# GRU, attention and experts on one core: scores ahead of the second attention, ScalarE's order, and the loads at the begin

## The chip, the cores and the metric

One core of a Trainium2 chip. The metric is the device time of one execution in microseconds, median of three. PE is TensorE, PEld its weight loads, ACT ScalarE, DVE VectorE, POOL GpSimd; SP issues most DMAs.

## What is computed

x is 32 sequences of 32 tokens of 256 channels. Cut to what matters:

```python
def cell(h, x):                       # 32 steps, one after the other
    gi, gh = x @ W_ih + b_ih, h @ W_hh + b_hh
    i_r, i_z, i_n = jnp.split(gi, 3, -1)
    h_r, h_z, h_n = jnp.split(gh, 3, -1)
    r, z = sigmoid(i_r + h_r), sigmoid(i_z + h_z)
    n = tanh(i_n + r * h_n)
    return (1 - z) * n + z * h
hs = scan(cell, cond, x)
q, k, v = heads(hs @ Wq.T), heads(hs @ Wk.T), heads(hs @ Wv.T)   # 32 heads of 64
q, k = rope(q), rope(k)
a = softmax(causal(q @ k.T / 8))
x = x + merge(a @ v) @ Wo.T + bo
y = causal_conv(x, cond) + b          # depthwise, 32 taps
# then 8 experts: silu(y @ w1) * (y @ w2) @ w3, the two best by router, weighed
x = x + experts(y)
```

With 32 tokens in a sequence, the local and the global heads of the reference are the same causal attention.

## The kernel before

Each engine has its own program in the kernel, and semaphores join them. Nothing is scheduled by a tool: the order of the calls in each engine's part is the order of its work.

**Begin and recurrence.** SP loads the gate biases, `wih`, the state weights `whh` (gates R, then N and Z), then the rows of x from step `X_FIRST` on; ACT's queue loads the start state and the first `X_FIRST` steps. PE runs `WARM` products on zeros (`keep_clock`), among them those that write the banks, then sums the biases (L535). ACT halves two gates' weights into `whh_half` (L826), converts the first two inputs (`x_now`, L808) and seeds the banks; the loop of 16 turns does two steps each. From turn `A_SPLIT` on ACT and POOL split the attention and expert weights (`arena`, loaded in two parts that are cut at `A_SPLIT_2`) in high and low f16 halves.

**Attention.** 8 groups of 4 heads. All products of projections are threefold (L469 to L471: high by low, low by high, high by high). For a group g and a half of the sequences: PE projects keys and queries (`project_qk`), DVE's `rotate` multiplies by sines and cosines (L1104, L1105), SP swaps the sine products between partition halves by DMA (`swap`, L410), POOL adds (`add_products`, L1417), ACT copies the keys into block-diagonal form (`spread_k`, L883), PE makes the scores (`score`, L604), DVE masks, shifts, normalizes and transposes (`softmax_front`, `softmax_back`), ACT takes the exponential (L906) and copies the transposed probabilities into block-diagonal form (`spread_p`, four copies of 32 partitions, L923). PE attends (`attend`, L628, opened by one product on zeros, L619), ACT and DVE split the result (`head_o` L911, `tail_o` L1142), PE projects it (`project_o`), DVE adds it to x2 (`add_o`, L1150). The weights of later groups are loaded by SP, `head_qk`, `head_v` and `head_w_o` on ACT make their high halves, POOL makes the low ones (`split_weights`, L1422 and L1424), and SP loads the next only when POOL is done.

**Order around the change.** The groups are worked in a pipeline: `group(g)` (g from 0 to 5, a hardware loop) does the second attention half of group g, all scores and the values of g + 1, and the key and query projections of g + 2; `last_groups(6)` does the rest. On PE a turn of the loop is

```python
attend(g, 1)
score(g + 1, 0)
project_o(g, HALF_FIRST)
project_qk(g + 2, 0, range(1))
```

and then scores (g+1, 1), the other projections, values, `attend(g + 1, 0)`. `project_qk(g + 2, 0, range(1))` overwrites banks that `project_o` has filled, so it waits until DVE has taken three of the four parts:

```python
pe.wait_ge(x2_updated, j * 4 + (pair - 1))
```

`score` waits for `k_spread` and `qk_rotated`, `attend` for `prob_spread` and, in its second half, for two `o_split`, `project_v` for `v_w_ready`, `project_o` for `o_w_ready` and `o_split`. DVE's turn begins with two `tail_o`, `rotate(g+1, 1, 1)`, two `tail_o`, `softmax_front(g+1, 0)`, four `add_o`. Ahead of the loop, each engine has the first group's work written out.

**After attention.** The convolution as products with spread weights (`conv_bd`, split by POOL's `split_conv`, spread by SP), then the experts in four quarters of the tokens.

Of the kernel before, what the change touches and what calls it, by code (L numbers as in the profile page):

```python
# [30 lines left out]
ACT = mybir.ActivationFunctionType  # L31
# [60 lines left out]
A_SPLIT, A_SPLIT_2, A_SPLIT_END = 3, 9, A_LOOPS - 2  # L92
# [3 lines left out]
X_FIRST = 4  # L96

R, N, Z = range(3)
WARM = 20
# [10 lines left out]
def block_kernel(nc: bass.Bass, x_t, h0, w_ih, w_hh, gate_bias, w_first, w_qk, w_v, w_o, bo, tables, w_conv, conv_b, out):  # L110
    ctx = ExitStack()
    with ctx:
# [6 lines left out]
        def sem(name):  # L119
            return ctx.enter_context(nc.semaphore(name))  # L120
# [152 lines left out]
        whh_loaded = [sem(f"whh_loaded{part}") for part in range(2)]  # L273
# [65 lines left out]
        prob_spread = sem("prob_spread")  # L339
        attended = sem("attended")  # L340
# [40 lines left out]
        def _(sp):  # L381
            sp.dma_start(bias_raw[:, :], gate_bias).then_inc(bias_loaded, 16)
            sp.dma_start(wih, w_ih).then_inc(wih_loaded, 16)
            sp.dma_start(whh[:, R], w_hh[:, R]).then_inc(whh_loaded[0], 16)
            sp.dma_start(whh[:, N:Z + 1], w_hh[:, N:Z + 1]).then_inc(whh_loaded[1], 16)
            sp.dma_start(xT[:, :, X_FIRST:STEPS, :], x_t[:, :, X_FIRST:STEPS, :]).then_inc(x_loaded, 16)

            sp.wait_ge(update_gates, 2)
            for part in range(2):
                cut = (A_SPLIT_2 - A_SPLIT) * SPLIT_STEP  # L390
                cols = slice(cut) if part == 0 else slice(cut, SPLIT_COLS)
                sp.dma_start(arena[:, cols], w_first[:, cols]).then_inc(first_loaded[part], 16)
# [73 lines left out]
        def _(pe):  # L466
# [65 lines left out]
            keep_clock(WARM - 5, ps_qk[:, 0, :])  # L532
            pe.wait_ge(ones_ready, CB)
            pe.wait_ge(bias_ready, 1)
            pe.matmul(ps_qk[:, 1, 0:4 * CW], ones16[:, :], bias16[:, :], start=True, stop=True).then_inc(bias_summed, 1)  # L535
            pe.wait_ge(wih_loaded, 16)
# [74 lines left out]
            def attend(g, half):  # L611

                pe.wait_ge(prob_spread, g * 2 + (half + 1))
                if half == 0:
                    pe.wait_ge(v_ready, g * 4 + 4)
                elif attended_in(g, half) is ps_o:
                    pe.wait_ge(o_split, g * 4 + 2)

                pe.matmul(attended_in(g, half)[0:HEAD_DIM, 0, 0:STEPS], warm[:, 0:HEAD_DIM], warm[:, 0:STEPS], start=True, stop=True,  # L619
                          skip_group_check=True)  # L620
                for hp in range(HP):
                    for tile in range(TILES_H):
                        for e in range(2):
                            head = 2 * hp + e
                            at = (hp * TILES_H + tile) * PAIR
                            for pair in range(2):
                                rows = slice(PAIR * pair, PAIR * (pair + 1))
                                mm = pe.matmul(attended_in(g, half)[HEAD_DIM * e:HEAD_DIM * (e + 1), pair, at:at + PAIR],  # L628
                                               v_s[rows, half * TILES_H + tile, head * HEAD_DIM:(head + 1) * HEAD_DIM],
                                               p_bd[rows, half, tile * PER_GROUP + head, :], start=True, stop=True,  # L630
                                               skip_group_check=True)
                mm.then_inc(attended, 2)
# [18 lines left out]
            def group(g):  # L651

                attend(g, 1)
                score(g + 1, 0)
                project_o(g, HALF_FIRST)
                project_qk(g + 2, 0, range(1))
                score(g + 1, 1)
                project_qk(g + 2, 0, range(1, 2))
                pe.wait_ge(v_w_ready, g + 1)
                project_v(g + 1)  # L660
                project_qk(g + 2, 1, range(1))
                attend(g + 1, 0)
                project_qk(g + 2, 1, range(1, 2))

            def last_groups(g):

                attend(g, 1)
                score(g + 1, 0)
                pe.wait_ge(x2_updated, g * 4 + 4)
                project_o(g, HALF_FIRST)  # L670
                pe.wait_ge(v_w_ready, g + 1)
                project_v(g + 1, range(1))
                score(g + 1, 1)
                project_v(g + 1, range(1, 4))
                attend(g + 1, 0)
                attend(g + 1, 1)
                project_o(g + 1, CHANNELS_FIRST)
# [117 lines left out]
        def _(act):  # L795
# [10 lines left out]
            act.wait_ge(x_first_loaded, 16)  # L806
            for u in range(2):
                nc.scalar.activation(x_now[:, u, :, :], xT[:, :, u, :], ACT.Copy, scale=STATE_SCALE).then_inc(x_ready, 1)  # L808
# [13 lines left out]

            act.wait_ge(none_kept, 1)
            for n, (part, gate) in enumerate(((0, R), (1, N))):
                act.wait_ge(whh_loaded[part], 16)
                last = nc.scalar.activation(whh_half[:, n], whh[:, gate].rearrange("p k c g -> p (k c g)"), ACT.Copy, scale=0.5)  # L826
            last.then_inc(kept_turned, 1)
# [28 lines left out]
            gru_steps(0, False)  # L856
            act.wait_ge(x_loaded, 16)
            with act.Fori(1, A_SPLIT) as i:
                gru_steps(i, False)
# [58 lines left out]
            def spread_p(g, half, blocks=range(TILE_B)):  # L918
# [5 lines left out]
                if b == TILE_B - 1:  # L924
                    last.then_inc(prob_spread, 1)

            def group(g):
                head_o(g, 0)
                head_o(g, 1)
                head_qk(g + 2, 0)  # L930
                spread_k(g + 1, 0)
# [10 lines left out]
                spread_p(g + 1, 1)  # L942

            def last_groups(g):
                head_o(g, 0)
                head_o(g, 1)
                spread_k(g + 1, 0)
                head_o(g, 2)
                head_o(g, 3)
                spread_k(g + 1, 1)  # L950
                head_v(g)
                head_w_o(g, WO_LAST_AT)
                exponent(g + 1, 0)
                spread_p(g + 1, 0, range(1))
                take_v(g + 1, range(1))
                spread_p(g + 1, 0, range(1, 2))
                take_v(g + 1, range(1, 2))
                exponent(g + 1, 1)
                spread_p(g + 1, 0, range(2, TILE_B))
                take_v(g + 1, range(2, 4))  # L960
                spread_p(g + 1, 1)
# [10 lines left out]
            take_v(0, range(3, 4))  # L972
            spread_p(0, 0, range(2, TILE_B))
            exponent(0, 1)
# [61 lines left out]
        def _(dve):  # L1036
# [18 lines left out]
            nc.vector.transpose(stateT[:, 1, :, :].rearrange("p e b -> p (e b)"), state[:, :]).then_inc(state_ready, 1)  # L1055

            def seed_cand(u):
                nc.vector.tensor_copy(gate_n(u), bias_s_n).then_inc(cand_seeded, 1)
# [3 lines left out]
            for u in range(2):  # L1062
                seed_cand(u)

# [105 lines left out]
            def last_groups(g):  # L1170
# [8 lines left out]
                softmax_back(g + 1, 1)  # L1179
                for n in range(4):  # L1180
                    tail_o(g + 1, n)
# [195 lines left out]
        def _(pool):  # L1377
# [88 lines left out]
            add_products(GROUPS - 1, 0, 1)  # L1466
            add_products(GROUPS - 1, 1, 0)
            add_products(GROUPS - 1, 1, 1)

            pool.wait_ge(qk_rotated, 4 * GROUPS)  # L1470
            split_all(raw_v, V_AT, 4 * (GROUPS - 2) + SPLITS + 1, v_w_ready)
            split_all(raw_o, WO_LAST_AT, 4 * (GROUPS - 2) + SPLITS + 2, o_w_ready)
# [92 lines left out]
```

## Time and profile before

| | before |
|---|---|
| median of 3 runs, us | 384.75 (383.89 to 386.73) |
| profiled execution, us | 384.09 |
| its span, us | 382.2 |
| mean granted clock of PE | 0.984 |
| PE busy | 357.4 us, 94% |
| DVE busy | 306.6 us, 80% |
| ACT busy | 228.8 us, 60% |
| POOL busy | 199.0 us, 52% |
| chain that ended last, PE's share | 75% |

Times in the profile count from the first instruction. The granted clock is in parts of 2.4 GHz. Matmuls overlap, so their durations are longer than their distance in time. The recurrence lies from 10 to 84 us, the attention from 82 to 303 us (the loop's six turns from 116 to 272 us), the convolution to 312 us, the experts to the end.

### The profile page before, as it was taken

The page shows a single profiled execution, that of the slowest core. Times are in us where ns is not written, and L with a number is a line of the kernel's source. Part 1 is how long each engine was busy: PE and PEld are TensorE (multiplying, and loading weights), DVE is VectorE, ACT ScalarE, POOL GpSimd, SP SyncE. Part 2 cuts the span into 40 slices and gives each one's busy share as a digit, 9 for nine tenths or more (in the row PEclk, how much of TensorE's full clock was granted, in tenths as well). Part 3 has the DMA queues.
Part 4 walks back from the last instruction along what each step waited for, and adds up shares of the span by engine and source line. Part 5 has one row for each costly group of instructions (what it writes and reads, how often), then busy time and mean ns, then how long its engine had stood idle before and what let it go on. Part 6 is the DMA issues. An engine that isn't in the chain of part 4 may idle for free.

```text
span 382.2 us, 19021 instructions
## 1 busy us (share of the span) xinstructions
PE 357.4 (94%) x8005; PEld 256.2 (67%) x8005; DVE 306.6 (80%) x716; ACT 228.8 (60%) x507; POOL 199.0 (52%) x171
## 2 busy tenths in 40 slices
PE   7899999899987999999999999999967999999995
PEld 3788888864645565764665656656546698888884
DVE  2677777779978979979799799798835887988886
ACT  4468888864568477585665774856657354444342
POOL 9345777754726757588479476788686000000000
PEclk9999999999998999999999999999988899999998
DMA  7491000017714344553642544525461200000000
GB/s 278 178 394 67 0 0 0 0 55 158 169 29 92 124 112 96 160 119 72 197 110 82 145 103 146 130 55 157 100 130 27 32 3 3 2 27 28 0 27 27
DMA packets 20742, 34.72 MB, mean 91 GB/s; under 512 B 11376, under 2 KB 12912, under 8 KB 20464
## 3 DMA queue, kind: packets, MB, share of 16 engines
q1 hardware_dynamic: 20304, 34.26, 32.5%
q8 instruction: 15, 0.25, 0.3%
q10 hardware_dynamic: 416, 0.16, 0.2%
q14 instruction: 7, 0.06, 0.0%
HBM read 15.54 MB, written 1.05 MB: 43 GB/s over the span
## 4 chain that ended last, share of the span: by engine, by line
PE 75%; DVE 9%; ACT 4%; issue 3%; DMA 3%; POOL 2%; SPq 2%; DVEq 0%; ACTq 0%; POOLq 0%
PE ps_qk L469 11%; PE ps_qk L470 10%; PE ps_qk L471 10%; PE ps_s L487 5%; PE ps_s L604 5%; PE ps_o L469 4%; PE ps_o L470 4%; PE ps_o L471 4%; PE ps_o L487 4%; PE ps_o L628 3%; PE ps_s L469 3%; PE ps_s L471 3%; PE ps_s L470 3%; PE ps_s L480 2%; SPq L410 2%
## 5 line engine op out<-in xcount | busy, mean ns | idle before, releaser
L1417 POOL TENSOR_TENSOR arena<-arena,w_gru 128x1024 f32<-128x1024 f32 x16 | 37.4, 2355 | 37.4 <-DMA w_gru<-arena 37.3
L923 ACT COPY p_bd<-turned 32x512 f32<-32x512 f32 x64 | 39.4, 615 | 18.9 <-DVE turned L1133 18.3
L469 PE MATMUL ps_qk<-hs_hi,w_lo 128*128 128x512 f16 (+2 forms) x132 | 49.0, 374 | 0.4 <-DVE hs_lo L1185 0.3
L471 PE MATMUL ps_qk<-hs_hi,w_hi 128*128 128x512 f16 (+2 forms) x132 | 48.9, 373 | 0.0
L470 PE MATMUL ps_qk<-hs_lo,w_hi 128*128 128x512 f16 (+2 forms) x132 | 48.9, 373 | 0.0
L1417 POOL TENSOR_TENSOR arena<-conv_bd,xT 128x1024 f32<-128x1024 f32 x16 | 37.8, 2362 | 17.6 <-DMA xT<-conv_bd 17.6
L883 ACT COPY k_bd<-arena 64x1024 f32<-64x1024 f32 x32 | 33.3, 1042 | 21.8 <-POOL arena L1417 21.6
L469 PE MATMUL ps_o<-w_hi,hs_lo 128*128 128x256 f16 x128 | 35.2, 275 | 3.5 <-POOL w_lo L1424 3.5
L469 PE MATMUL ps_s<-o_hi,w_lo 128*128 (+1 forms) x128 | 34.9, 273 | 0.5 <-DVE arena L1305 0.5
L470 PE MATMUL ps_o<-w_lo,hs_hi 128*128 128x256 f16 x128 | 35.2, 275 | 0.0
L471 PE MATMUL ps_o<-w_hi,hs_hi 128*128 128x256 f16 x128 | 35.2, 275 | 0.0
L471 PE MATMUL ps_s<-o_hi,w_hi 128*128 (+1 forms) x128 | 34.9, 273 | 0.0
L470 PE MATMUL ps_s<-o_lo,w_hi 128*128 (+1 forms) x128 | 34.9, 273 | 0.0
L1104 DVE TENSOR_TENSOR conv_bd<-ps_qk,tab 128x1024 f32<-128x1024 f32 x16 | 19.5, 1222 | 16.2 <-PE ps_qk L471 16.2
L916 ACT COPY v_s<-ps_o 128x512 f32<-128x512 f32 x32 | 18.6, 585 | 16.9 <-PE ps_o L471 16.6
L1394 POOL CAST hs_hi<-stateT 128x64 f32 (+1 forms) x31 | 14.7, 473 | 20.8 <-DVE stateT L1090 20.8
L1017 ACT CAST k_bd<-arena 128x256 f16<-128x256 f32 x32 | 13.0, 405 | 20.6 <-DVE arena L1305 20.6
L469 PE MATMUL ps_qk<-o_hi,w_lo 128*128 128x512 f16 x64 | 24.8, 387 | 0.2 <-DVE o_lo L1142 0.2
L470 PE MATMUL ps_qk<-o_lo,w_hi 128*128 128x512 f16 x64 | 24.8, 387 | 0.0
L471 PE MATMUL ps_qk<-o_hi,w_hi 128*128 128x512 f16 x64 | 24.4, 381 | 0.0
L469 PEld LDWEIGHTS ps_qk<-hs_hi,w_lo 128*128 128x128 f16 x132 | 12.8, 97 | 16.4 <-DVE x L1150 1.9
L471 PEld LDWEIGHTS ps_qk<-hs_hi,w_hi 128*128 128x128 f16 x132 | 12.9, 98 | 15.1
(180 smaller groups left out, 1050.4 us busy)
## 6 DMA issues: line engine op xcount, KB each, us to landing
w_gru<-arena SPq DMA_DIRECT2D x64, 128.0 KB, 2.5
xT<-conv_bd SPq DMA_DIRECT2D x64, 128.0 KB, 2.3
raw_qk<-w_qk_dram SPq DMA_DIRECT2D x6, 512.0 KB, 3.3
arena<-w_first_dram SPq DMA_DIRECT2D x1, 2520.0 KB, 10.3
arena<-w_first_dram SPq DMA_DIRECT2D x1, 2100.0 KB, 15.1
raw_v<-w_v_dram SPq DMA_DIRECT2D x7, 256.0 KB, 2.6
raw_o<-w_o_dram SPq DMA_DIRECT2D x7, 256.0 KB, 2.8
w_gru<-w_conv_dram SPq DMA_DIRECT2D x2, 512.0 KB, 3.3
```

Of the source, the lines that this page charges most:

```text
L469: pe.matmul(ps, a_lo, b_hi, start=first, stop=False)
L470: pe.matmul(ps, a_hi, b_lo, start=False, stop=False)
L471: return pe.matmul(ps, a_hi, b_hi, start=False, stop=last)
L487: mm = pe.matmul(bank[BATCH * c:BATCH * (c + 1), cols], rows[:, k, :], w[:, k, c, :], start=False, stop=last and k == KC - 1, skip_group_c ...
L604: mm = pe.matmul(ps_s[STEPS * b:STEPS * (b + 1), half, at:at + PAIR], q_s[:, hp, seq, :], k_bd[:, hp, seq, :, :], start=True, stop=True, s ...
L883: last = nc.scalar.copy(k_bd[rows, :, half * BH:(half + 1) * BH, e, :], k_s[rows, :, half * BH:(half + 1) * BH, :])
L916: nc.scalar.copy(v_s[:, 2 * n:2 * n + 2, :], ps_o[:, n % 2, :]).then_inc(v_ready, 1)
L923: last = nc.scalar.copy(p_bd[part, half, :, STEPS * (b % 2):STEPS * (b % 2 + 1)], turned[part, half, :, :])
L1017: nc.scalar.copy(hid_hi[:, e % 2, :], hid_f[:, e % 2, :]).then_inc(hidden_headed, 1)
L1104: nc.vector.tensor_tensor(into[:, 1], src, over(sin, 2 * BH), ALU.mult).then_inc(qk_sines, 1)
L1394: nc.gpsimd.tensor_copy(hi, stateT[:, u, :, :]).then_inc(hs_hi_saved, 1)
L1417: nc.gpsimd.tensor_tensor(into, cosines, sines, ALU.add).then_inc(qk_rotated, 1)
```

## The change

- PE: in the loop and in `last_groups`, `score(g + 1, 0)` stands ahead of `attend(g, 1)`.
- ACT: in the loop, `spread_k` of the next group and the first two `head_o` move from the begin of a turn to the end of the turn before; ahead of the loop `exponent(0, 1)` moves up, and `spread_k(1, 0)` and two `head_o` come ahead of `spread_p(0, 1)`.
- Last groups: `head_v` is first on ACT, and POOL splits the value weights ahead of the last two rotation sums and the output weights behind them (the wait for all sums, which stood ahead of both, stands behind them); `spread_k(7, 1)` goes behind the exponential; the last `spread_p` is shared, two blocks by ACT and two by DVE (with a new semaphore, `last_spread`).
- Begin: SP loads R, N, `wih`, Z in this order; the rest of x, now from step 6 on, is loaded behind `update_gates`, and the first part of the arena load ends at turn 5 instead of 9. PE's 20 warm products become 10 ahead of the bias sum and 4 behind it. ACT halves R and N before it takes the bias, and converts x last. DVE waits for Z ahead of the loop and makes the transposed state there.

```diff
@@ -91,3 +91,3 @@
-A_SPLIT, A_SPLIT_2, A_SPLIT_END = 3, 9, A_LOOPS - 2
+A_SPLIT, A_SPLIT_2, A_SPLIT_END = 3, 5, A_LOOPS - 2
 SPLITS = A_SPLIT_END - A_SPLIT
@@ -95,6 +95,6 @@
 SPLIT_COLS = SPLIT_STEP * SPLITS
-X_FIRST = 4
+X_FIRST = 6
 R, N, Z = range(3)
-WARM = 20
+WARM_FIRST, WARM_LAST = 5, 4
 KEEP_C = 4
@@ -272,3 +272,3 @@
         wih_loaded = sem("wih_loaded")
-        whh_loaded = [sem(f"whh_loaded{part}") for part in range(2)]
+        whh_loaded = [sem(f"whh_loaded{gate}") for gate in range(3)]
         none_kept = sem("none_kept")
@@ -339,2 +339,3 @@
         prob_spread = sem("prob_spread")
+        last_spread = sem("last_spread")
         attended = sem("attended")
@@ -382,8 +383,9 @@
             sp.dma_start(bias_raw[:, :], gate_bias).then_inc(bias_loaded, 16)
+            for gate in (R, N):
+                sp.dma_start(whh[:, gate], w_hh[:, gate]).then_inc(whh_loaded[gate], 16)
             sp.dma_start(wih, w_ih).then_inc(wih_loaded, 16)
-            sp.dma_start(whh[:, R], w_hh[:, R]).then_inc(whh_loaded[0], 16)
-            sp.dma_start(whh[:, N:Z + 1], w_hh[:, N:Z + 1]).then_inc(whh_loaded[1], 16)
-            sp.dma_start(xT[:, :, X_FIRST:STEPS, :], x_t[:, :, X_FIRST:STEPS, :]).then_inc(x_loaded, 16)
+            sp.dma_start(whh[:, Z], w_hh[:, Z]).then_inc(whh_loaded[Z], 16)
             sp.wait_ge(update_gates, 2)
+            sp.dma_start(xT[:, :, X_FIRST:STEPS, :], x_t[:, :, X_FIRST:STEPS, :]).then_inc(x_loaded, 16)
             for part in range(2):
@@ -531,3 +533,3 @@
             pe.matmul(ps_o[:, 1, :], warm[:, 0:P], warm[:, :], start=True, stop=True).then_inc(banks_written, 1)
-            keep_clock(WARM - 5, ps_qk[:, 0, :])
+            keep_clock(WARM_FIRST, ps_qk[:, 0, :])
             pe.wait_ge(ones_ready, CB)
@@ -535,2 +537,3 @@
             pe.matmul(ps_qk[:, 1, 0:4 * CW], ones16[:, :], bias16[:, :], start=True, stop=True).then_inc(bias_summed, 1)
+            keep_clock(WARM_LAST, ps_qk[:, 0, :])
             pe.wait_ge(wih_loaded, 16)
@@ -617,2 +620,4 @@
                     pe.wait_ge(o_split, g * 4 + 2)
+                else:
+                    pe.wait_ge(last_spread, 1)
@@ -652,4 +657,4 @@
-                attend(g, 1)
                 score(g + 1, 0)
+                attend(g, 1)
                 project_o(g, HALF_FIRST)
@@ -666,4 +671,4 @@
-                attend(g, 1)
                 score(g + 1, 0)
+                attend(g, 1)
                 pe.wait_ge(x2_updated, g * 4 + 4)
@@ -805,5 +810,8 @@
             nc.scalar.activation(state[:, :], state[:, :], ACT.Copy, scale=STATE_SCALE).then_inc(state_new, 1)
-            act.wait_ge(x_first_loaded, 16)
-            for u in range(2):
-                nc.scalar.activation(x_now[:, u, :, :], xT[:, :, u, :], ACT.Copy, scale=STATE_SCALE).then_inc(x_ready, 1)
+
+            act.wait_ge(none_kept, 1)
+            for n, gate in enumerate((R, N)):
+                act.wait_ge(whh_loaded[gate], 16)
+                last = nc.scalar.activation(whh_half[:, n], whh[:, gate].rearrange("p k c g -> p (k c g)"), ACT.Copy, scale=0.5)
+            last.then_inc(kept_turned, 1)
             act.wait_ge(banks_written, 1)
@@ -821,8 +829,5 @@
             seed_reset()
-
-            act.wait_ge(none_kept, 1)
-            for n, (part, gate) in enumerate(((0, R), (1, N))):
-                act.wait_ge(whh_loaded[part], 16)
-                last = nc.scalar.activation(whh_half[:, n], whh[:, gate].rearrange("p k c g -> p (k c g)"), ACT.Copy, scale=0.5)
-            last.then_inc(kept_turned, 1)
+            act.wait_ge(x_first_loaded, 16)
+            for u in range(2):
+                nc.scalar.activation(x_now[:, u, :, :], xT[:, :, u, :], ACT.Copy, scale=STATE_SCALE).then_inc(x_ready, 1)
@@ -855,6 +860,6 @@
-            gru_steps(0, False)
-            act.wait_ge(x_loaded, 16)
-            with act.Fori(1, A_SPLIT) as i:
+            with act.Fori(0, A_SPLIT - 1) as i:
                 gru_steps(i, False)
+            act.wait_ge(x_loaded, 16)
+            gru_steps(A_SPLIT - 1, False)
             act.wait_ge(first_loaded[0], 16)
@@ -923,10 +928,8 @@
                     last = nc.scalar.copy(p_bd[part, half, :, STEPS * (b % 2):STEPS * (b % 2 + 1)], turned[part, half, :, :])
-                if b == TILE_B - 1:
+                if b == TILE_B - 1 or len(blocks) == 2 and (g, half) == (GROUPS - 1, 1):
                     last.then_inc(prob_spread, 1)
+
             def group(g):
-                head_o(g, 0)
-                head_o(g, 1)
                 head_qk(g + 2, 0)
-                spread_k(g + 1, 0)
                 head_o(g, 2)
@@ -942,21 +945,21 @@
                 spread_p(g + 1, 1)
+                spread_k(g + 2, 0)
+                head_o(g + 1, 0)
+                head_o(g + 1, 1)
             def last_groups(g):
-                head_o(g, 0)
-                head_o(g, 1)
-                spread_k(g + 1, 0)
+                head_v(g)
                 head_o(g, 2)
                 head_o(g, 3)
-                spread_k(g + 1, 1)
-                head_v(g)
                 head_w_o(g, WO_LAST_AT)
                 exponent(g + 1, 0)
-                spread_p(g + 1, 0, range(1))
+                spread_k(g + 1, 1)
                 take_v(g + 1, range(1))
-                spread_p(g + 1, 0, range(1, 2))
+                spread_p(g + 1, 0, range(3))
                 take_v(g + 1, range(1, 2))
                 exponent(g + 1, 1)
-                spread_p(g + 1, 0, range(2, TILE_B))
+                spread_p(g + 1, 0, range(3, TILE_B))
                 take_v(g + 1, range(2, 4))
-                spread_p(g + 1, 1)
+
+                spread_p(g + 1, 1, range(2))
                 for n in range(4):
@@ -972,4 +975,7 @@
             take_v(0, range(3, 4))
-            spread_p(0, 0, range(2, TILE_B))
             exponent(0, 1)
+            spread_p(0, 0, range(2, TILE_B))
+            spread_k(1, 0)
+            head_o(0, 0)
+            head_o(0, 1)
             spread_p(0, 1)
@@ -1054,3 +1060,2 @@
             nc.vector.transpose(freshT, state[:, :]).then_inc(fresh_turned, 1)
-            nc.vector.transpose(stateT[:, 1, :, :].rearrange("p e b -> p (e b)"), state[:, :]).then_inc(state_ready, 1)
@@ -1064,2 +1069,5 @@
+            dve.wait_ge(whh_loaded[Z], 16)
+            nc.vector.transpose(stateT[:, 1, :, :].rearrange("p e b -> p (e b)"), state[:, :]).then_inc(state_ready, 1)
+
             with dve.Fori(0, A_LOOPS) as i:
@@ -1179,2 +1187,7 @@
                 softmax_back(g + 1, 1)
+                dve.wait_ge(prob_turned, (g + 1) * 2 + 2)
+                for b in range(2, TILE_B):
+                    part = slice(STEPS * b, STEPS * (b + 1))
+                    last = nc.vector.tensor_copy(p_bd[part, 1, :, STEPS * (b % 2):STEPS * (b % 2 + 1)], turned[part, 1, :, :])
+                last.then_inc(last_spread, 1)
                 for n in range(4):
@@ -1466,8 +1479,9 @@
             add_products(GROUPS - 1, 0, 1)
+
+            split_all(raw_v, V_AT, 4 * (GROUPS - 2) + SPLITS + 1, v_w_ready)
             add_products(GROUPS - 1, 1, 0)
             add_products(GROUPS - 1, 1, 1)
+            split_all(raw_o, WO_LAST_AT, 4 * (GROUPS - 2) + SPLITS + 2, o_w_ready)
             pool.wait_ge(qk_rotated, 4 * GROUPS)
-            split_all(raw_v, V_AT, 4 * (GROUPS - 2) + SPLITS + 1, v_w_ready)
-            split_all(raw_o, WO_LAST_AT, 4 * (GROUPS - 2) + SPLITS + 2, o_w_ready)
             zero_conv(1)
```

## Rows read from the trace of the kernel before

**Rows 1.** Stretches, PE: from:to, us, busy (instructions), granted clock, DMA share, GB/s.

```profile
2.00:10.00 8.00, 6.88 (x102) 1.00 0.94 341
110.00:255.00 145.00, 141.40 (x2086) 0.99 0.45 116
286.00:288.00 2.00, 2.00 (x42) 0.50 0.05 8
```

**Rows 2.** Waits of PE: engine, line, who released it; total us, times, longest.

```profile
PE ps_o L469 <- POOL w_lo L1424: 3.5, 1, 3.5
```

**Rows 3.** Timeline, begin: start, us, engine, line, operation, count [idle before <- releaser].

```profile
3.31 4.10 PE L525 MATMUL ps_qk<-warm 128*128 128x512 f16 x15
...
7.30 0.40 ACT L808 ACTIVATE x_now<-xT 128x64 f32<-128x64 f32 x2 [3.06 <-DMA xT<-x_t_dram]
7.62 0.37 ACT L811 COPY bias_s<-ps_qk 128x256 f32<-128x256 f32 x1
...
8.32 1.15 ACT L826 ACTIVATE soft<-w_gru 128x512 f32<-128x512 f32 x2
...
8.46 0.43 PE L480 MATMUL ps_o<-w_gru,x_now 128*32 128x64 f32 x16 [0.94 <-DVE ps_o L1058]
...
9.52 0.43 PE L487 MATMUL ps_s<-soft,turned 128*32 128x64 f32 x16 [0.17 <-ACT soft L826]
```

**Rows 4.** DMA issues: out<-in, queue, count, KB each, median us to landing.

```profile
w_gru<-w_ih_dram SPq DMA_DIRECT2D x1, 768.0 KB, 4.6
...
xT<-x_t_dram ACTq DMA_DIRECT2D x1, 128.0 KB, 6.1
```

**Rows 5.** Timeline, first turn of the loop over head groups.

```profile
108.46 0.60 ACT L906 ACTIVATE ps_s<-soft 128x512 f32<-128x512 f32 x1
...
111.47 1.19 DVE L1104 TENSOR_TENSOR conv_bd<-ps_qk,tab 128x1024 f32<-128x1024 f32 x1
111.58 2.50 ACT L923 COPY p_bd<-turned 32x512 f32<-32x512 f32 x4 [2.52 <-DVE turned L1133]
...
115.74 2.08 ACT L883 COPY k_bd<-arena 64x1024 f32<-64x1024 f32 x2
...
116.06 0.20 PE L619 MATMUL ps_o<-warm 128*64 128x32 f16 x1 [3.00 <-DVE o_lo L1142]
...
117.96 1.93 PE L604 MATMUL ps_s<-k_bd,arena 128*32 128x64 f32 x64 [0.60 <-ACT k_bd L883]
```

**Rows 6.** Timeline, a later turn of that loop.

```profile
195.24 1.16 PE L628 MATMUL ps_o<-p_bd,v_s 64*64 64x64 f32 x64
...
196.40 1.10 PE L604 MATMUL ps_s<-k_bd,arena 128*32 128x64 f32 x64
196.47 1.07 ACT L911 CAST o_hi<-ps_o 128x512 f16<-128x512 f32 x2 [0.20 <-PE ps_o L628]
...
197.49 1.28 DVE L1142 TENSOR_TENSOR o_lo<-ps_o,o_hi 128x512 f16<-128x512 f32 x2
...
198.68 0.69 DVE L1115 TENSOR_TENSOR ps_s<-ps_s,tab 128x512 f32<-128x512 f32 x1
...
200.74 1.88 DVE L1150 SCALAR_TENSOR_TENSOR x<-ps_qk,x 128x512 f32<-128x512 f32 x3
...
202.67 0.39 PE L469 MATMUL ps_qk<-hs_hi,w_lo 128*128 128x512 f16 x1
```

**Rows 7.** Timeline, POOL: the next group's key and query sums.

```profile
214.89 4.67 POOL L1417 TENSOR_TENSOR arena<-arena,w_gru 128x1024 f32<-128x1024 f32 x2 [5.09 <-DMA w_gru<-arena]
```

**Rows 8.** Chain that ended last, last head groups: start us, us, what.

```profile
272.18 0.23 PE ps_qk L471
...
282.22 1.16 POOL w_lo L1424
...
285.07 1.87 PE ps_s L604 x64
...
299.40 0.39 PE ps_qk L469
```

More of the change, by code:

```diff
@@ L382, in _ @@
             sp.dma_start(bias_raw[:, :], gate_bias).then_inc(bias_loaded, 16)
+            for gate in (R, N):
+                sp.dma_start(whh[:, gate], w_hh[:, gate]).then_inc(whh_loaded[gate], 16)
             sp.dma_start(wih, w_ih).then_inc(wih_loaded, 16)
-            sp.dma_start(whh[:, R], w_hh[:, R]).then_inc(whh_loaded[0], 16)
-            sp.dma_start(whh[:, N:Z + 1], w_hh[:, N:Z + 1]).then_inc(whh_loaded[1], 16)
+            sp.dma_start(whh[:, Z], w_hh[:, Z]).then_inc(whh_loaded[Z], 16)
+            sp.wait_ge(update_gates, 2)
             sp.dma_start(xT[:, :, X_FIRST:STEPS, :], x_t[:, :, X_FIRST:STEPS, :]).then_inc(x_loaded, 16)
-            sp.wait_ge(update_gates, 2)
             for part in range(2):
@@ L651, in group @@
             def group(g):
+                score(g + 1, 0)
                 attend(g, 1)
-                score(g + 1, 0)
                 project_o(g, HALF_FIRST)
@@ L665, in last_groups @@
             def last_groups(g):
+                score(g + 1, 0)
                 attend(g, 1)
-                score(g + 1, 0)
                 pe.wait_ge(x2_updated, g * 4 + 4)
@@ L854, in gru_steps @@
                     nc.scalar.activation(arena[:, cols], arena[:, cols], ACT.Copy, scale=SPLIT).then_inc(w_scaled, 1)
-            gru_steps(0, False)
+            with act.Fori(0, A_SPLIT - 1) as i:
+                gru_steps(i, False)
             act.wait_ge(x_loaded, 16)
-            with act.Fori(1, A_SPLIT) as i:
-                gru_steps(i, False)
+            gru_steps(A_SPLIT - 1, False)
             act.wait_ge(first_loaded[0], 16)
@@ L972, in _ @@
             take_v(0, range(3, 4))
+            exponent(0, 1)
             spread_p(0, 0, range(2, TILE_B))
-            exponent(0, 1)
+            spread_k(1, 0)
+            head_o(0, 0)
+            head_o(0, 1)
             spread_p(0, 1)
```

## The prediction

> **What bounds the kernel now.** I first read the busy shares by stretch. Between 110 and 255 us, where the loop over head groups runs, PE is busy 141.4 of 145 us at the full clock [rows 1], so this loop is bound by PE's own work, and only what stands in PE's order can shorten it. Next the waits of PE. Apart from the recurrent begin there is one long wait in the last groups, 3.5 us for POOL's tail of the value weights [rows 2], and a pair ahead of the loop's first turn, 3.0 us for `tail_o` and 0.60 us for `k_bd` [rows 5]. A third look, at granted clock, shows what a long wait costs beyond itself: behind the 3.5 us one, PE stands at 0.50 (1.2 GHz) [rows 1], and a score that takes 1.10 us elsewhere [rows 6] takes 1.87 and 1.93 us [rows 5, 8]. Last the begin: PE starts its first input products at 8.46 us, behind the first input load, which lands at 1.19 + 6.1 = 7.3 us and holds ScalarE (ACT) for 3.06 us [rows 3, 4].
>
> All sums are made against the profiled execution, 384.09 us (span 382.2); the median of the three timed runs, 384.75 us, is 0.66 us above it.
>
> **The begin.** The bytes move at about 341 GB/s [rows 1]. `wih` (768 KB) landed at 1.19 + 4.6 = 5.8 us [rows 4]. It now has 512 KB of state weights and 64 KB more of input ahead of it or beside it, 0.59 MB or 1.7 us: 7.5 us. State weights R and N and the input (704 KB, 0.72 MB, 2.1 us behind the biases that land near 3.1, and 0.3 us for the completion) are there near 5.5 us. ACT then halves them, 1.15 us, takes `bias_s` and writes the seeds, 8.32 - 7.62 = 0.70 us, and converts the first input, 0.25 us [rows 3]: 7.65 us. The bias product no longer waits for 15 warm products (4.10 us from 3.31 on, 0.27 us each); 5 of them end by 5.0 us, so it isn't late. DVE's wait for Z (256 KB behind `wih`, some 0.8 us) ends near 8.4 us; the product that reads it comes more than 1.5 us after PE starts. So PE starts at about 7.65 and not 8.46, and the 0.17 us that it then waited for ACT's halving [rows 3] goes too: 0.81 + 0.17, I take **-0.9 us**; bounds 0 (the input or `wih` a microsecond late) and -1.5. Moving the rest of the input behind `update_gates` and cutting the first arena load at 5 instead of 9 loops puts 0.85 MB ahead of 4.7 MB, 2.5 us at that rate, in a stage whose loads end long before they are used except for the input rows, due at the loop's third turn, about 6 us after their issue; I cost it at nothing.
>
> The Trainium skill speaks against the shorter warm-up (TensorE: Matmul & The Clock Gate, "What's actually happening"): an idle array goes back to half rate. PE would idle 1.7 us here between 5.9 and 7.6 us. By that rule the time would be the third rival's, 379.2 us. The trace has slow scores behind waits of 3.0 and 3.5 us [rows 5, 2], and nothing on 1.7 us.
>
> **The loop's first turn.** ACT's new order is `exponent(0,1)` ahead of the second half of `spread_p(0,0)`, then `spread_k(1,0)` and two `head_o` ahead of `spread_p(0,1)`. `exponent` goes from 108.46 to the end of DVE's shift, 107.4; DVE's back half follows, and its `rotate` starts at 110.4 instead of 111.47 [rows 5]. The two copies that are left end at 109.3, so attention (0,0) starts 0.24 us later than now. `spread_k` 2.08, two `head_o` 1.07 and four copies 2.50 us then run on one another's heels: 111.4, 112.5, 115.0. PE, free for the pair at 116.06 - 3.00 = 113.06 now, comes to it 0.24 us later at most; scores run at once (keys since 111.4), until 114.4, and attention waits for the copies, 115.0, starts its real products at 115.15 and ends at 116.2. Now it is through with both at 117.96 + 1.93 = 119.9 [rows 5]. That is 3.7 us earlier, before what follows.
>
> **Every turn of the loop.** Here the swap costs. Call S the start of attention's products. In the later turn, attention runs at 195.24, scores at 196.40, `project_o` from 197.5, and the next key projection at 202.67 [rows 6]. That projection overwrites banks that `project_o` filled, and waits for the third `add_o`. DVE's third `add_o` ends at 200.74 + 1.88 = 202.62: PE reaches it with no slack at all. In the new order scores (1.10 us) no longer lie between attention and `project_o`. From S: `head_o` can start 1.16 us on (the products' duration, 195.24 to 196.40), the tails once the first of two `head_o` is done (1.07/2 and a semaphore, 0.62 us), 1.19 us for both (197.49 to 198.68), `softmax_front` 2.06 us (198.68 to 200.74), three `add_o` 1.88 us, the semaphore 0.05: S + 6.96 us. PE from S: 1.16 us of attention and 202.67 - 197.50 = 5.17 us of `project_o`, S + 6.33. So **PE waits some 0.65 us in each of the six turns**, a wait that doesn't exist now. Two tails in front of `rotate`, held by ACT's later `head_o(.,0)` and `(.,1)`, delay `rotate` by 0.4 us, but it still ends 0.3 us before the tails of S, so it adds nothing. Idle gaps this short should not move the clock.
>
> The first turn's lead shrinks too. Key projection starts at 122.1 instead of 125.6: 3.5 us. Its second half waits 0.25 us for POOL, whose splits start with ACT's `head_qk` (114.97, 0.2 us earlier than now only). The load of `raw_o` and with it the swaps of the next group stand behind POOL's splits on SP's queue; from their end to the sums is a wait of 5.09 us, and the sums take 4.67 us for two [rows 7]. They end at about 138.0 and 140.3, `spread_k` at 140.15, two `head_o` and their tails at 142.0, and attention of the second turn, due at 141.5, waits 0.55 us. From then on the chains fit into the longer turn (now 25.77 us, from 195.24 to the same point of three turns on, 272.41 + 0.13 [rows 6, 8]; then 26.4 us; POOL's sums end 3.5 us before the scores that need them, as now). The lead at the turns' ends: 3.25, 2.0, 1.4, 0.75, 0.1, -0.5 us. The loop as a whole gives **+0.5 us**: what the first turn wins, six waits take back.
>
> **The last groups.** Count from E, the end of the projection ahead of the swapped pair, now 272.18 + 0.23 = 272.4 [rows 8]. Now the value weights' tail ends at 282.22 + 1.16 = 283.4, E + 11.0, as POOL splits them behind the rotation sums of the last keys, which wait for DMA; the second part of `project_o` of the last group starts at 299.40, E + 27.0 [rows 8]. New: `head_v` stands first on ACT (E - 0.25), POOL's two passes (2.3 us) end at E + 2.7, long before PE is through with scores, attention and `project_o` at E + 7.5. No wait there. `project_v` pair 0 (12 products of half the width of those that take 5.2/24 us) takes 1.3 us: 8.8. Scores (7,1) need the last keys: DVE's `rotate` starts at E + 0.45, its sines land with POOL 5.0 us later, sums 2.35 us, E + 9.05; ACT's `spread_k`, behind `exponent(7,0)` (E + 6.95), ends at E + 9.07. Scores to 10.2, pairs 1 and 2 to 12.8, pair 3 to 14.15. DVE's front half of (7,1) ends at 12.45, exponential 13.1, back half 15.5. Attention (7,0) waits for ACT's last `take_v`, 14.9, to 16.15. The probabilities of (7,1) are now copied by both engines, two blocks each. DVE's price for such a 32x512 copy stands in no row: between nothing and the 0.69 us that it takes for four times the rows [rows 6]; I take ACT's 2.50/4 = 0.62 us, as it reads the same tiles: both end at 16.8. Attention (7,1) from 17.0, `head_o` at 18.15, tails to 20.05, second part of `project_o` at **E + 20.1**. That is 6.9 us less than 27.0. Its parts are the 3.5 us wait, the half clock behind it and behind a later wait (some 2 us; the new order has no gap over 0.8 us), and 1.25 us by which two engines shorten the copies. POOL's convolution weights end at E + 18.6 and their spreading near E + 25, needed at about E + 29: covered by 4 us. **-6.9 us**, bounds -4.5 (half clock returns once, last sums late by 1.5 us) and -7.5.
>
> Sum: -0.9 + 0.5 - 6.9 = -7.3: 376.8 us against 384.09, which in terms of the median is 377.4 us.
>
> **The rivals.**
> - *The loop does not wait.* If `add_o` comes in time (say records make the DVE chain look longer than it is), the first turn's 3.25 us stay. 384.75 - 0.9 - 3.3 - 6.9 = 373.6 us. Against it: the present turn has `add_o` end 0.05 us before PE's start [rows 6]. Chance 0.13.
> - *The end gives less.* DMA for the last keys lands later, as now the 5.0 us holds for an idle queue, or the clock falls ahead of attention (7,1): -4.5 instead of -6.9, 379.8 us. Chance 0.15.
> - *The clock falls in the begin.* PE's share of a state step is near a us of 2.3; at 1.2 GHz each step costs up to 0.9 us more, two steps 1.8: 379.2 us. The rule cited above is this rival; that PE goes 1.7 us idle speaks for it, that it took 3.0 us in the rows against. Chance 0.12.
> - *Slower.* Scores ahead of attention make PE meet the pair (g+1, 0, 1) sums and `spread_k` 1.1 us earlier. I have the sums ready 1.4 us before. If DMA and ACT take 3 us more in each turn, PE waits 3.0 - 1.4 = 1.6 us in each of six turns for keys, 9.6 us: 377.4 + 9.6 = 387.0 us; it decides from a lateness of 1.4 + 7.3/6 = 2.6 us on. The POOL chain is near closing (its wait of 5.09 us [rows 7] stands in each turn), which speaks for some loss; the extra 0.65 us in each turn speaks against. Chance 0.06; another 0.08 for a part of it that leaves the time within 1%.
> - *My forecast*, the lost lead and the full end: 0.46; its own range 376 to 379.
>
> Range: 373.3 to 381.3 us. Differences under about 1% (3.8 us) are what a measurement of this kernel can't tell from no change. Faster by more than that: the first three rivals and my forecast, 0.86, less 0.02 for two of the losses together: 0.84. Within: 0.08 + 0.02 = 0.10. Slower: 0.06.
>
> **What would show it.** In the changed kernel: a wait of PE for DVE's `add_o` (line 1150) of about 0.65 us, six times, and turns of 26.4 us instead of 25.77; the first state product of step 0 at about 8.6 us; no wait for POOL's `w_lo`, no granted clock of 0.50 between 280 and 300 us; the last `project_o`'s second part 20 us after E. No wait for `add_o` would make the first rival true; PE waits for POOL's sums or `k_bd` inside the loop the fourth; half clock at 8 to 12 us the third.

## The result and the profile after

| | before | after |
|---|---|---|
| median, us (17 runs each) | 385.37 | 382.94 |
| ratio (95% interval) | 1 | 0.994 (0.992 to 0.9961) |
| profiled execution, span, us | 384.09, 382.2 | 383.21, 381.2 |
| mean granted clock | 0.984 | 0.986 |
| PE, DVE, ACT, POOL busy, us | 357.4, 306.6, 228.8, 199.0 | 356.1, 309.9, 228.3, 199.0 |

2.4 us were gained, 0.6%: within 1%, where I had forecast 377.4 us and gave "within" 0.10. The runs below were timed on other chips, where the kernel before took 384.56 to 385.59 us, so each time stands with its ratio to the kernel before on the same chip, and runs are compared by these ratios. One of the four executions of the last run took 412.58 us at a granted clock of 0.852 and is left out.

The waits of PE in the kernel after (total us, times, longest), which answer to [rows 2]:

```profile
PE ps_qk L471 <- DVE x L1158: 3.7, 6, 0.7
...
PE ps_s L624 <- DVE p_bd L1191: 2.6, 1, 2.6
PE ps_o L482 <- DMA w_gru<-w_ih_dram: 2.4, 1, 2.4
```

The 3.5 us wait for `w_lo` is gone. Three took its place: six for the third `add_o` (now L1158), one for DVE's share of the last `spread_p` (L1191), one for `wih`. The stretches, as [rows 1] (PE, PEld, DVE, ACT, POOL busy, granted clock, DMA share, GB/s):

```profile
2.00:10.00 8.00, 5.63 (x54) 2.69 (x56) 1.49 (x7) 4.47 (x12) 7.69 (x3) 0.93 0.77 239
110.00:255.00 145.00, 140.22 (x2120) 84.23 (x2120) 124.35 (x165) 94.37 (x144) 96.45 (x65) 1.00 0.46 116
...
292.00:294.00 2.00, 0.19 (x5) 0.18 (x5) 1.97 (x2) 0.88 (x2) 1.39 (x1) 0.56 0.00 0
294.00:296.00 2.00, 2.00 (x66) 1.88 (x66) 0.99 (x2) 0.00 (x0) 0.00 (x0) 0.50 0.51 81
```

The kernel before had half clock three times in attention: from 118 to 121 us, behind the 3.0 us wait, from 284 to 288, behind the 3.5 us wait, and from 295 to 298, under attention (7,1). Two stretches of it (PE's busy time, granted clock, DMA share, GB/s):

```profile
118.00:120.00 2.00, 2.00 (x65) 0.50 0.85 195
...
296.00:298.00 2.00, 2.00 (x54) 0.50 0.86 129
```

The first two are gone. The third, which the prediction counted on losing too, now lasts from 292 to 299 us, longer than before. From 2 to 10 us the mean rate is 239 GB/s where it was 341, in part because the rest of x is no longer loaded in that time. The timeline of the begin, as [rows 3]:

```profile
6.58 0.63 ACT L815 ACTIVATE soft<-w_gru 128x512 f32<-128x512 f32 x1 [1.83 <-DMA w_gru<-w_hh_dram]
...
8.99 0.65 PE L482 MATMUL ps_o<-w_gru,x_now 128*32 128x64 f32 x16 [2.37 <-DMA w_gru<-w_ih_dram]
...
10.24 0.68 PE L489 MATMUL ps_s<-soft,turned 128*32 128x64 f32 x16
```

The same later turn as [rows 6], now scores first:

```profile
195.19 1.10 PE L607 MATMUL ps_s<-k_bd,arena 128*32 128x64 f32 x64
...
196.36 1.16 PE L633 MATMUL ps_o<-p_bd,v_s 64*64 64x64 f32 x64
...
201.47 2.47 DVE L1158 SCALAR_TENSOR_TENSOR x<-ps_qk,x 128x512 f32<-128x512 f32 x4
...
203.40 0.39 PE L471 MATMUL ps_qk<-hs_hi,w_lo 128*128 128x512 f16 x1 [0.59 <-DVE x L1158]
```

And the end of attention, for [rows 8], in the timeline:

```profile
290.08 1.16 PE L633 MATMUL ps_o<-p_bd,v_s 64*64 64x64 f32 x64
290.54 1.25 ACT L928 COPY p_bd<-turned 32x512 f32<-32x512 f32 x2 [0.70 <-DVE turned L1141]
290.54 3.13 DVE L1191 COPY p_bd<-turned 32x512 f32<-32x512 f32 x2
290.99 2.39 POOL L1455 TENSOR_TENSOR arena<-w_gru,arena 128x1024 f16<-128x1024 f32 x1
...
293.81 0.20 PE L624 MATMUL ps_s<-warm 128*64 128x32 f16 x1 [2.57 <-DVE p_bd L1191]
293.95 1.99 PE L633 MATMUL ps_s<-p_bd,v_s 64*64 64x64 f32 x64
```

ACT's two copies take 1.25 us, DVE's two 3.13 us: the second waits until POOL's instruction, which started first, ends at 293.38. Then attention runs at half clock, 1.99 us instead of 1.16.

**Where the time went**, from the two profiled executions. The recurrence ends at 84.84 instead of 83.90: +0.94. The swapped pair begins at E = 274.33 instead of 272.41, so the loop adds 274.33 - 272.41 - 0.94 = +0.98. The second part of the last `project_o` starts at 298.40, E + 24.07, where it was 299.40, E + 26.99: -2.92. Sum -1.00, the difference of the spans (382.2 to 381.2).

### The profile page after: what moved, and what is told of

Its sections match the earlier page's. It is cut to its first block, busy times and chain, and to the rows that moved or that the text cites. A ratio compares the mean times of both kernels' runs of the same rounds, so it can differ in the third digit from the quotient of the medians.

```text
span 381.2 us, 19004 instructions
## 1 busy us (share of the span) xinstructions
PE 356.1 (93%) x7999; PEld 255.8 (67%) x7999; DVE 309.9 (81%) x718; ACT 228.3 (60%) x505; POOL 199.0 (52%) x171
## 4 chain that ended last, share of the span: by engine, by line
PE 46%; DVE 15%; issue 12%; POOL 11%; ACT 9%; DMA 4%; SPq 3%; DVEq 0%; ACTq 0%; POOLq 0%
PE ps_s L489 5%; POOL arena L1430 5%; PE ps_qk L471 4%; PE ps_o L489 4%; PE ps_qk L472 4%; PE ps_qk L473 4%; PE ps_s L471 3%; PE ps_s L473 3%; PE ps_s L472 3%; PE ps_o L473 2%; PE ps_o L471 2%; PE ps_o L472 2%; POOL w_lo L1437 2%; ACT k_bd L888 2%; SPq L412 2%
## 5 line engine op out<-in xcount | busy, mean ns | idle before, releaser
L928 ACT COPY p_bd<-turned 32x512 f32<-32x512 f32 x62 | 38.2, 615 | 10.2 <-DVE turned L1141 9.6
L1023 ACT CAST k_bd<-arena 128x256 f16<-128x256 f32 x32 | 13.0, 405 | 20.2 <-DVE arena L1318 20.1
L1150 DVE TENSOR_TENSOR o_lo<-ps_o,o_hi 128x512 f16<-128x512 f32 x30 | 19.3, 684 | 7.0 <-ACT o_hi L916 6.6
```

The costliest lines, as they stand in the source:

```text
L928: last = nc.scalar.copy(p_bd[part, half, :, STEPS * (b % 2):STEPS * (b % 2 + 1)], turned[part, half, :, :])
L1023: nc.scalar.copy(hid_hi[:, e % 2, :], hid_f[:, e % 2, :]).then_inc(hidden_headed, 1)
L1150: nc.vector.tensor_tensor(part_o(o_lo, half, pair), attended_part(g, half, pair), part_o(o_hi, half, pair), ALU.subtract)\
```

## The experiments

Theory after the result: (a) the begin is worth nothing, (b) the six `add_o` waits eat the first turn's lead, (c) the end loses its gain to one DVE copy that stands behind POOL, and to the half clock behind that. Each kernel is the changed one with the edit shown, unless it says otherwise.

**The begin undone**: the constants, the loads and the orders of the begin as before.

```diff
-A_SPLIT, A_SPLIT_2, A_SPLIT_END = 3, 5, A_LOOPS - 2
+A_SPLIT, A_SPLIT_2, A_SPLIT_END = 3, 9, A_LOOPS - 2
-X_FIRST = 6
+X_FIRST = 4
...
```

> The changed kernel with the whole begin as it was before (load order, 20 warm products in one piece, ScalarE's order, x from step 4, arena cut at 9). Theory: the changed begin costs, as wih lands at 8.9 us behind small packets and PE, idle since 6.6 us, then works at half clock until 12.3 us; undone, the recurrence should end at about 83.9 us instead of 84.8 and the time fall by about 0.9 us, to 382.0. Rival: the begin is neutral and the 0.9 us is scatter between executions: the recurrence ends at 84.8 here too and the time stays 382.9.

Measured 383.05 us, ratio 0.9933 (0.9905 to 0.9961): no different from the changed kernel (0.994). In its profile the recurrence ends at 85.06 us, not at the 83.9 expected. The begin brings and costs nothing that can be measured.

**The loop unswapped**, ACT's new order kept:

```diff
             def group(g):
-                score(g + 1, 0)
                 attend(g, 1)
+                score(g + 1, 0)
```

> The changed kernel with attend(g,1) ahead of score(g+1,0) again, in the loop only; ScalarE's new order stays. Theory: the swap took the 1.1 us of scores away that covered ScalarE's and VectorE's work between attention and the key projection, so the six waits of 0.6 us for the third add_o go (3.7 us), while the first turn gives back 1.1 us (scores no longer run while the copies finish): 382.9 - 3.7 + 1.1 = 380.3 us. Rival: the waits come from ScalarE's later head_o(.,0) and (.,1), which stay: waits and time as now, 382.9, or 384 with the first turn's loss.

Measured 384.18 us, ratio 0.9964 (0.9942 to 0.9986). That misses the 380.3 expected and is near the 384 of its rival, though the waits are not where the rival had them. Its waits of PE:

```profile
PE ps_o L624 <- DVE o_lo L1150: 3.3, 5, 0.8
...
PE ps_o L624 <- ACT p_bd L928: 2.0, 2, 1.8
```

The `add_o` waits are gone, but `attend` waits for its two tails (0.66 us in the mean, five times). ACT's two `head_o` now stand behind `spread_k`, which takes 2.10 us and itself waits for POOL's sums:

```profile
192.76 2.10 ACT L888 COPY k_bd<-arena 64x1024 f32<-64x1024 f32 x2 [0.21 <-POOL arena L1430]
...
194.88 1.07 ACT L916 CAST o_hi<-ps_o 128x512 f16<-128x512 f32 x2
```

So ACT's new order costs a wait of its own when attention comes first; with scores first they cover it (in the turn shown of the changed kernel attention, at 196.36, follows them at once), and the wait for `add_o` comes in its place. No run has scores first with ACT's old order.

**POOL held** until DVE's copies are done:

```diff
+                    pool.wait_ge(last_spread, 1)
```

(in `split_conv`, ahead of its CAST, L1453)

> The changed kernel with POOL's second split of convolution weights held until VectorE's two copies of probabilities are done. Theory (VectorE's copy is shut out by POOL's operation, it took 2.47 us beside it): both copies together end within 1.3 us of their start instead of 3.1, PE waits 0.8 us instead of 2.6 for attention (7,1), its clock may stay up: 1.8 us less from the wait and up to 2.5 us from the clock, 378.6 to 381.1 us, unless the later convolution weights are then awaited. Rival: a copy into this tile is slow on VectorE by itself: 3.1 us as now, time 382.9 or more.

Measured 379.89 us, ratio 0.9857 (0.9829 to 0.9885), by the ratios 3.2 us less than the changed kernel. DVE's two copies by duration (min/median/max ns), first in the changed kernel, then here:

```profile
L1191 DVE COPY p_bd<-turned x2: 654/1559/2464, 290.5 to 291.2; 32x512 f32<-32x512 f32 x2
```

```profile
L1191 DVE COPY p_bd<-turned x2: 419/421/423, 289.6 to 290.0; 32x512 f32<-32x512 f32 x2
```

And the attention half behind it, in the timeline:

```profile
291.02 1.16 PE L633 MATMUL ps_s<-p_bd,v_s 64*64 64x64 f32 x64
```

With POOL out of the way each copy takes 0.42 us, attention starts 1.88 us behind the one before it instead of 3.87, and at full clock. The second part of `project_o` starts at 294.22; E is 273.65 here: E + 20.57, against the 20.1 predicted.

**Another operation in place of the copy**, a reduction over one element, with the same result and POOL free:

```diff
-                    last = nc.vector.tensor_copy(p_bd[part, 1, :, STEPS * (b % 2):STEPS * (b % 2 + 1)], turned[part, 1, :, :])
+                    last = nc.vector.tensor_reduce(p_bd[part, 1, :, STEPS * (b % 2):STEPS * (b % 2 + 1)],
+                                                   turned[part, 1, :, :].rearrange("p r (t o) -> p r t o", o=1), AX.X, ALU.max)
```

> The changed kernel with VectorE's two copies made as reductions over an axis of length one (same values, same tiles, another operation), POOL as it is. Theory of the shut-out copy, if only the copy's fast form meets POOL: 0.6 to 0.7 us each, 1.3 us together, wait of PE 0.8 us, 378.6 to 381.1 us. Rival of the slow tile: 3.1 us as now and 382.9 us. If any VectorE operation on these tiles is held by POOL: one of the two near 2.5 us again.

Measured 380.41 us, ratio 0.986 (0.9832 to 0.9887). Beside POOL's instruction:

```profile
291.13 1.37 DVE L1191 TENSOR_REDUCE p_bd<-turned 32x512 f32<-32x512 f32 x2
291.60 2.37 POOL L1456 TENSOR_TENSOR arena<-w_gru,arena 128x1024 f16<-128x1024 f32 x1
...
292.65 0.18 PE L624 MATMUL ps_s<-warm 128*64 128x32 f16 x1 [0.81 <-DVE p_bd L1191]
```

Both run at once, 1.37 us for two and 2.37 for POOL's. So it is the copy that POOL holds up, not every DVE instruction. The Trainium skill has this as a rule (SBUF — State Buffer, "Who interferes with whom"): a copy of VectorE can take the port pair shared with GpSimd, which is held for a whole instruction, and a reduction never contends. The traces agree with it: 3.13 us for the two copies in the changed kernel, 0.85 us with POOL held, 1.37 us as a reduction.

**The last groups alone**, on the kernel before (no edit of begin and loop; ACT's `head_o` and `spread_k` for the last pair stay at the begin of the last groups, as the loop doesn't do them):

> The kernel before with the last groups' edits alone (value weights split first, ScalarE's and PE's order there, copies shared with VectorE). Theory: these edits carry the whole gain of the change, 2.9 us by the two traces (24.1 us instead of 27.0 from the last swapped pair to the second part of the last project_o), loop and begin give nothing: 385.5 - 2.9 = 382.6 us, and VectorE's second copy is shut out by POOL here too (PE waits about 2.6 us). Rival: the loop's edits carry some of the gain, as the first turn's lead of 3 us is not all lost: 384 or more here.

Measured 382.94 us, ratio 0.9943 (0.9916 to 0.997). That is the changed kernel's ratio of 0.994: the end carries the gain, as far as intervals of half a per cent can tell. PE waits 2.6 us for DVE's copy here too.

**The new order in the first turn only**: PE's and ACT's first turn as in the change, the later ones as before.

```diff
-            with pe.Fori(0, GROUPS - 2) as g:
+            group(0, True)
+            with pe.Fori(1, GROUPS - 2) as g:
```

(and the same on ACT, where `head_o` and `spread_k` of later turns go back to their begin)

> The changed kernel with the new order only in the first turn of the loop (written out ahead of it); the five turns behind it have the order of the kernel before on PE and ScalarE. Theory: the first turn's lead (about 3.2 us) was lost to waits of 0.65 us in each turn, which belong to the new order; here the waits go, turns take 25.75 us and the lead stays: 382.9 - 3.9 + 0.4 = about 379.4 us. Rival: the lead is lost whatever the order, as POOL's sums for the third group hold the second turn; time 382 or more, with waits of PE for POOL or k_bd.

Measured 378.95 us, ratio 0.9855 (0.9818 to 0.9892), by the ratios 3.3 us less than the changed kernel. Its waits of PE show one `add_o` wait instead of six:

```profile
PE ps_s L624 <- DVE p_bd L1201: 2.4, 1, 2.4
...
PE ps_qk L471 <- DVE x L1168: 0.7, 1, 0.7
...
PE ps_s L607 <- ACT k_bd L892: 0.6, 1, 0.6
```

E is at 270.50, the recurrence's end at 84.32: 186.18 us between, against 189.49 in the changed kernel and 272.41 - 83.90 = 188.51 in the kernel before. So the loop is 3.3 us shorter than the changed one and 2.3 us shorter than before. The lead at the end of the first turn is 3.0 us (the next pair begins at 141.14 instead of 143.76, from a recurrence that ends 0.42 us later), 0.2 less than the 3.25 that I had worked out. It lasts through the later turns; the last pair's scores, which come first there, then wait 0.6 us for `k_bd`.

**The clock kept** by 12 products on zeros between the last two attention halves:

```diff
+                keep_clock(12, ps_s[:, 0, :])
```

> The changed kernel with 12 products on zeros on PE between attention (7,0) and attention (7,1), where it waits for VectorE's copy: same wait, busy array. Theory: half clock behind this wait costs 0.8 us in the attention and 1.7 us in eight products of project_o: up to 2.5 us less, 380.4 us, in executions where the clock fell; the wait itself stays. Rival: the clock isn't what costs there, the chain over ScalarE and VectorE is: 382.9 us.

Measured 381.89 us, ratio 0.9921 (0.9895 to 0.9946), in between. Attention (7,1) takes 1.16 us again, but still starts 3.92 us behind (7,0):

```profile
291.68 3.16 DVE L1192 COPY p_bd<-turned 32x512 f32<-32x512 f32 x2
...
295.15 1.16 PE L633 MATMUL ps_s<-p_bd,v_s 64*64 64x64 f32 x64
```

In its profile the second part of `project_o` is at 298.35, E + 22.50 (E 275.85): the half clock behind the wait costs 24.07 - 22.50 = 1.6 us, and the wait the remaining 22.50 - 20.57 = 1.9 us to the run with POOL held. The ratios show 0.7 of the 1.6 us, with intervals that overlap, so the timed runs alone don't show what the clock costs.

**Both mends**, first turn only and POOL held:

> The changed kernel with the new order in the first turn only and POOL held off VectorE's copies (the run on the held POOL and the run on the first turn together). Theory: the two are independent, 3.0 us and 3.5 us less than the changed kernel: 376.4 us. Rival: one hides the other, or the convolution's weights come late once PE is earlier: 378 or more.

Measured **376.44 us**, ratio 0.978 (0.9748 to 0.9812). That is 8.1 us less than the 384.56 of the kernel before on the same chip, and 6.2 us less than the changed kernel by the ratios, where the two gains alone come to 3.2 + 3.3: they add up within the intervals. It beats both kernels.

**A longer warm-up** on top of that:

```diff
-WARM_FIRST, WARM_LAST = 5, 4
+WARM_FIRST, WARM_LAST = 5, 18
```

> The kernel of the run with both mends, with 18 instead of 4 zero products behind the bias sum, so that TensorE has no gap in the begin until about 9.5 us. That the half clock of the begin costs (theory): the input products of step 0 take 0.6 to 0.7 us at the full clock and not 1.25 us, so the recurrence ends 0.6 us earlier than in an execution whose clock fell with the weights landing at the same time; median within 1 us of the 376.44 us of the kernel without them, 375.8 expected. Rival: PE is not what the first steps wait for, and nothing moves but the granted clock at 9 to 12 us: 376.4. Counter case: the 18 products end behind the landing of the input weights and hold PE, 377.0 us.

Measured 378.11 us, ratio 0.9815 (0.9791 to 0.9839), an interval that overlaps that of both mends, and not the 375.8 expected; the span of the profiled execution is 375.2 against 375.4. The clock stays at 1.00 in the begin, and nothing is gained. The last zero product ends at 9.43 us and the first input product follows at 9.50, while ACT has converted the first input by 8.8, so the zero products may have held PE, the counter case of the expectation:

```profile
5.38 4.05 PE L527 MATMUL ps_qk<-warm 128*128 128x512 f16 x18
9.50 0.43 PE L482 MATMUL ps_o<-w_gru,x_now 128*32 128x64 f32 x16
```

The profile has one wait that is longer than its like in the changed kernel (0.8 us), which no theory here foresaw and which was not followed up:

```profile
PE ps_s L607 <- POOL arena L1440: 1.7, 1, 1.7
```

**And `wih` issued first** on top of that:

```diff
+            sp.dma_start(wih, w_ih).then_inc(wih_loaded, 16)
             for gate in (R, N):
                 sp.dma_start(whh[:, gate], w_hh[:, gate]).then_inc(whh_loaded[gate], 16)
-            sp.dma_start(wih, w_ih).then_inc(wih_loaded, 16)
```

> As the run before in this call, but SyncE issues the input weights (one load with long rows) ahead of state weights R and N (short rows); everything else stays. If it is the order of the loads that costs the begin its gain: the rate between 3 and 5 us is back at 280 to 370 GB/s as in the kernel before (209 to 253 in the new order), the input weights land near 5.8 to 6.2 us, R and N near 7.5, and PE starts its input products behind ScalarE's halving, bias and seeds near 8.9 us: no earlier than in the other order, so the time is the same within 0.5 us. Rival, the first rows of x cost the rate (192 KB instead of 128 KB beside the rest): the rate stays at 210 to 250 GB/s and the input weights land near 7 us.

Measured 377.55 us, ratio 0.9797 (0.9762 to 0.9833), the same as the run before it (three executions). The stretches from 3 to 6 us, in the kernel after and then here:

```profile
3.00:4.00 1.00, 1.00 (x4) 0.34 (x3) 0.00 (x0) 0.96 (x4) 1.00 (x1) 1.00 1.23 229
4.00:5.00 1.00, 1.00 (x3) 0.30 (x2) 0.64 (x2) 0.75 (x3) 1.00 (x1) 1.00 0.83 209
5.00:6.00 1.00, 1.00 (x5) 0.49 (x4) 0.00 (x0) 0.00 (x0) 1.00 (x1) 1.00 0.97 332
```

```profile
3.00:4.00 1.00, 1.00 (x4) 0.33 (x3) 0.00 (x0) 0.96 (x3) 1.00 (x1) 1.00 1.03 326
4.00:5.00 1.00, 1.00 (x3) 0.30 (x2) 0.64 (x2) 0.27 (x2) 1.00 (x1) 1.00 0.83 297
5.00:6.00 1.00, 1.00 (x4) 0.45 (x3) 0.00 (x0) 0.00 (x0) 1.00 (x1) 1.00 0.84 229
```

The low rate goes with the state weights (2 KB in each partition, against 6 KB of `wih`), wherever they stand, and not with the 64 KB more of input, which both kernels have. `wih` lands 4.6 us after its issue as before, but R only at 7.93, and the input products start at 10.19: later than the 8.9 expected, with ACT's last seed ending at 10.20 and PE's zero products near 10.2, so this run doesn't tell which of them held PE.

## Why the prediction failed, step by step

1. **Begin, predicted -0.9, measured +0.94 in the profile and 0 in the medians.** The step "1.7 us: 7.5 us" failed: I moved 0.59 MB at 341 GB/s, the mean of the old order from 2 to 10 us, and 3 to 5 us ran at 209 to 229. `wih` lands at 2.1 + 6.5 = 8.6 us. The other branch was late too: ACT got N at 6.58 us, where I had R and N near 5.5, and converted the first input only by 8.2, so PE could not have started at 7.65 even with `wih` in time; it started at 8.99. The second half of the error is my base. The profiled execution of before was the earliest of the three with the old begin, which start the input products at 8.46, 9.36 and 9.16 us and end the recurrence at 83.90, 85.06 and 84.87. The new begin starts them between 8.46 and 9.91 in seven executions and ends between 84.16 and 85.75. I took a difference of 0.9 us out of one sample of something that varies by 1 us.
2. **The third rival** named the half clock in the begin, and it does occur, in four of these seven. But its price was wrong: over these ten executions the time from the first input product to the recurrence's end is 75.16 to 75.71 us in the six with the clock full and 75.75 to 75.85 in the four with it halved, 0 to 0.7 us and not 1.8. It is back at 1.00 by 14 us in all four.
3. **The loop, predicted +0.5, measured +0.98.** The waits came as worked out: six, 0.62 us in the mean against 0.65, for the third `add_o`; turns of 26.38 us (168.82 to 195.19) against 26.4. In the turn shown the chain runs as I had it: attention's products start at S = 196.36 and the key projection at 203.40, S + 7.04 against S + 6.96. The mechanism and the size of the wait were right. The lead at the turns' ends (from the starts of the pairs in both kernels, the 0.94 us of the recurrence added) was 3.1, 1.6, 1.0, 0.35, -0.3, -1.0 us against 3.25, 2.0, 1.4, 0.75, 0.1, -0.5: the missing half microsecond is lost in the first two turns, 0.1 and 0.25 us, and in small parts behind them. What I had at nothing was ACT's later `head_o` ("it adds nothing"): that holds in the changed kernel, but the unswapped run shows a wait of 0.66 us in each turn from it once scores don't cover it. The first rival, that the loop doesn't wait, is out for this kernel; the run with the first turn alone kept 3.0 of its 3.25 us through the loop, and 2.3 to its end.
4. **The last groups, predicted -6.9, measured -2.92.** The value weights are no longer waited for, as forecast. The miss of 24.07 - 20.1 = 3.97 us has three terms. Sums and value copies come late: attention (7,0) at E + 15.75 instead of 15.0, 0.75. The step "I take ACT's 2.50/4 = 0.62 us" gave 17.0 for attention (7,1), and it came at 19.62: 2.62 - 0.75 = 1.87 for the copy. The rest, 3.97 - 0.75 - 1.87 = 1.35, is the half clock. I had bounded the copy by 0.69 us from above, by a row of another operation: the 0.69 us at 198.68 [rows 6] is a TENSOR_TENSOR, which POOL, at work beside it until 199.29, did not hold up (its line is below). So the step that failed is the price of the copy: one DVE operation was priced by another, and POOL's part in it was put at nothing; "the new order has no gap over 0.8 us" hung on it. The second rival had the place (the clock falls ahead of attention (7,1)) but not the cause, and its bound of -4.5 was too tight.

```profile
196.93 2.36 POOL L1417 TENSOR_TENSOR arena<-conv_bd,xT 128x1024 f32<-128x1024 f32 x1 [0.29 <-DMA xT<-conv_bd]
```

5. The sum of what was mis-sized: 1.8 (begin) + 0.5 (loop) + 4.0 (end) = 6.3 us, the whole distance from -7.3 to -1.0.

## What to carry to other kernels

Before a copy is moved to VectorE, look at what GpSimd runs in that stretch: here the copy's price was its own 0.42 us or, behind GpSimd's instruction, 2.46 us, and the wait brought the half clock with it. A row of another operation doesn't bound it. When a reordering wins a lead once but adds a wait to each turn, write the first turn out and leave the others alone. A difference under 1 us in the first 10 us of a kernel needs several profiled executions, not one.

## What was not expected of the hardware

- A 32x512 f32 copy of DVE took 0.42 us alone and 2.46 us behind one POOL instruction of 2.39 us; as a reduction it took 0.68 us beside the same instruction. POOL's instruction took 2.35 us with the copies done, 2.37 us beside the reductions and 2.39 us ahead of the held copy.
- Between 3 and 5 us, loads ran at 209 to 229 GB/s in the changed kernel, where the state weights moved (2 KB in each partition), and at 297 to 326 with `wih` (6 KB) first. Over all executions it was 194 to 280 GB/s with the state weights first (eight) and 278 to 369 in the old order (three).
- A wait of 2.57 us was enough for the half clock (0.56 in the stretch at 292 us), one of 2.86 us in the begin was followed by full clock in the run with the first turn only, and one of 2.37 us by half clock. The length of the last wait alone doesn't tell.
